# Node rows loaded behind the first two adjacency loads, and their query sums spread over two groups, in a two-layer graph attention kernel

## The chip, the cores and the metric

The kernel runs on all eight cores of one Trainium2 chip. Each core owns 512 of the 4096 nodes. A core has five engines that run side by side: TensorE (PE in the profile, with PEld for its weight loads), VectorE (DVE), ScalarE (ACT), GpSimd (POOL) and SyncE (SP), and 16 DMA engines that serve the queues of all of them. The metric is the device time of the slowest core in microseconds (us), as the median over runs.

## The reference

Two layers of graph attention over the same dense adjacency matrix, each with a residual and a layer norm. A row's attention weight is a softmax over its neighbours, of a leaky ReLU of the sum of a query term and a key term.

```
def _L0_gnn_ref(item_embs, entity_embs, adj, W, a):
    Wh = item_embs @ W
    We = entity_embs @ W
    scores = (Wh @ a1)[:, None] + (We @ a2)[None, :]
    e = jnp.where(scores > 0, scores, ALPHA * scores)
    e = jnp.where(adj > 0, e, NEG_BIG)
    attention = jax.nn.softmax(e, axis=1)
    entity_emb_weighted = attention @ entity_embs
    h_prime = entity_emb_weighted + item_embs
    return jax.nn.elu(h_prime)
...
x = _layernorm(x + _L0_gnn_ref(x, L0_gnn_entity_embs, adj, L0_gnn_W, L0_gnn_a), axis=-1)
x = _layernorm(x + _L1_gnn_ref(x, adj, L1_gnn_W, L1_gnn_a), axis=-1)
```

x is 4096 x 64 in f32 and adj is 4096 x 4096 in int32. The second layer has the same shape of work with other weights.

## The kernel before

Every core computes the first layer for all 4096 queries and the second for its own 512. The queries stand in G = 8 groups of 512 (GT = 4 tiles of 128 each), the keys in T = 32 tiles of 128. One step k is one key tile against one group: group n = k // 32, tile jt = k % 32; 256 steps make the first layer, 32 more the second. In a step VectorE writes a masked score (`score_step`, line 863) into one of five banks, TensorE adds a row to the bank (`fill`, line 1228), ScalarE takes the exponential (`exp_step`, line 556), and TensorE uses the result twice (`use`, line 1246; `count`, line 1259). TensorE's program puts four or eight steps together: three fills, four uses, three fills, the counts, two fills, four uses.

The adjacency of a group comes in a load of four chunks of eight key tiles (`load`, line 358, on POOL's DMA queue): a chunk is 8 x 128 x 512 values, 2 MiB read as int32 and 1 MiB written as bf16. There are three slots (SLOTS = 3), so loads 0, 1 and 2 are issued at the start, and load g + 3 when group g has been scored and the guard pass of group g + 1 is far enough along. All chunks stand in one queue, in order.

Before group g can start, TensorE makes a guard pass over its whole adjacency (`guard_sums`, line 1201: 32 matmuls, eight to a chunk, each chunk waited for by the semaphore `chunk_in`). The guard pass for group 0 runs before the first step. That for group 1 runs in TensorE's order at step 16 of group 0, that for group 2 at step 16 of group 1, and those for groups 3 to 7 at step 4 of the group before. TensorE runs its instructions in order: while a guard pass waits for a chunk, all fills and uses behind it wait too. VectorE then works the guard sums up (`guard`), which needs the columns s_over and s_rest of that group's tiles.

These columns come from the query sums. For group 0 they are made before the first step from the rows x of group 0. For the other groups `other_queries` multiplies 8 tiles of x at a time by the query weights (line 725) and reduces them (line 730), into the tile `attended`, which is not yet in use then, and at the end writes the offsets s_over and s_rest for all 28 tiles at once (lines 741 and 742). It is a generator: `next(others)` runs one piece of it behind the scores of the steps in OTHERS_AT.

SP's queue brings the weights, the entities (values, 1 MiB), nodes_T for group 0 (transposed rows of one group, 128 KiB), x of group 0, nodes_T for group 1, then x of the other seven groups (896 KiB) once chunk 2 of load 0 is in, and then nodes_T for groups 2 to 7, each when a half of its buffer is free.

Of the kernel before, what the change touches and what calls it, by code (L numbers as in the profile page):

```python
# [5 lines left out]
ALU = mybir.AluOpType  # L6
ACT = mybir.ActivationFunctionType
AX = mybir.AxisListType
# [21 lines left out]
CHUNKS = 4  # L30


def two_attention_layers(nc, adj, entities, nodes, nodes_T, weights_of_layers, out):

    _, T, F = nodes.shape
    N = T * P
    B = out.shape[0]
    GT = B // P
# [22 lines left out]
    OWN_ROWS_AT, OWN_AT = 15, 16  # L61
    EXP_NEG_AT = 25
    WEIGHTS_AT = 15
    OTHERS_AT = (5, 7, 9, 11, 13, 15, 17, 19, 21)
    ATTENDED_ROWS_AT, ROWS_AT = T - 1, (5, 10)
    LAST_ACC_AT, LAST_DEN_AT = 2, 4
    LAST_ROWS_AT, LAST_AT = (3, 7), 9
# [3 lines left out]
    with ExitStack() as ctx:  # L71
        def sb(name, shape, dt):
            return ctx.enter_context(nc.sbuf_tensor(name, shape, dt))
# [4 lines left out]
        def sem(name):  # L78
            return ctx.enter_context(nc.semaphore(name))
# [3 lines left out]
        x = sb("x", [P, T, F], F32)  # L83
# [34 lines left out]
        s_col = sb("s_col", [P, T + GT], F32)  # L118
# [34 lines left out]
        values_in = sem("values_in")  # L153
        first_nodes_in = sem("first_nodes_in")
        nodes_in = sem("nodes_in")
        chunk_in = [[sem(f"chunk_in{s}_{c}") for c in range(CHUNKS)] for s in range(SLOTS)]
        nodes_T_in = [sem(f"nodes_T_in{i}") for i in range(2)]
        query_weights_done = sem("query_weights_done")
# [90 lines left out]
        def s_use(n):  # L249
            return 2 * n  # L250
# [17 lines left out]
        def over(row, count):  # L268
            return row.unsqueeze(1).to_broadcast([P, count, F])
# [47 lines left out]
        @block.sync  # L317
        def _(sp):
            def load_nodes_T(g):

                h = g % 2 * HALF
                sp.dma_start(nodes_T_sb[h:h + HALF, :], nodes_T[g]).then_inc(nodes_T_in[g % 2], 16)

            sp.dma_start(w_sb[:, :], weights_of_layers).then_inc(weights_in, 16)
            sp.dma_start(values[0][:, :, :], entities).then_inc(values_in, 16)
            load_nodes_T(0)
            sp.dma_start(x[:, 0:GT, :], nodes[:, 0:GT, :]).then_inc(first_nodes_in, 16)
            load_nodes_T(1)

            sp.wait_ge(chunk_in[0][CHUNKS - 2], 16)  # L330
            sp.dma_start(x[:, GT:T, :], nodes[:, GT:T, :]).then_inc(nodes_in, 16)
            for g in range(2, G):
                sp.wait_ge(rows_spread, s_use(g - 2) + 1)
                load_nodes_T(g)

            sp.wait_ge(normed, G + 1)
            sp.dma_start(out.rearrange("(p t) f -> p t f", t=GT),
                         values[0][:, OWN, :]).then_inc(stored, 16)
            sp.wait_ge(stored, 16)
# [199 lines left out]
        def _(act):  # L539
# [81 lines left out]
            def square_last(n, rows):  # L621


                act.wait_ge(mean_made, n - G + 2)
                _, room = last_room(n if n < G else LAST)
                for t in range(GT):
                    last = nc.scalar.activation(room[:, t, :], rows[:, t, :], ACT.Square, scale=0.125,
                                                bias=last_stats[:, 2, t:t + 1],
                                                accum_out=last_stats[:, 5, t:t + 1])
                last.then_inc(squared, 1)  # L630
# [65 lines left out]
        def _(dve):  # L696
            steps = [0]

            def step(ins):
                ins.then_inc(dve_step, 1)  # L700
                steps[0] += 1
                return steps[0]
# [8 lines left out]
            few_products = attended[:, :, :, :].rearrange("p m t (h f) -> p (m t h) f", f=F)  # L711
# [6 lines left out]

            def other_queries():

                room = few_products.shape[1] // 2
                dve.wait_ge(nodes_in, 16)
                for first in range(GT, T, room):
                    tiles = slice(first, min(first + room, T))
                    at = step(dve.tensor_tensor(few_products[:, 0:tiles.stop - first, :], x[:, tiles, :],
                                                over(w_all[:, 0, QUERIES, :], tiles.stop - first),
                                                ALU.mult))
                    yield
                    dve.wait_ge(dve_step, at)
                    at = step(dve.tensor_reduce(s_col[:, tiles],  # L730
                                                few_products[:, 0:tiles.stop - first, :],
                                                AX.X, ALU.add))
                    yield
                    dve.wait_ge(dve_step, at)
                offsets(0, slice(GT, T))
                yield

            def offsets(layer, tiles):

                s = s_col[:, tiles]  # L740
                step(dve.tensor_scalar(s_over[:, tiles], s, span[:, layer, 5:6], None, ALU.subtract))
                step(dve.tensor_scalar(s_rest[:, tiles], s, SLOPE * UNIT, shift[:, layer:layer + 1],
                                       ALU.mult, ALU.subtract))
# [387 lines left out]
            for k in range(STEPS):  # L1131
# [3 lines left out]
                if k == 0:  # L1135
                    others = other_queries()
                if k in OTHERS_AT:
                    next(others, None)
# [357 lines left out]
```

## Time and profile before

| what | value |
|---|---|
| runs of the kernel before | 363.47, 362.57, 363.38 us, median 363.38 |
| profiled execution, its own time | 363.97 us |
| its span (first to last instruction, slowest core, core 0) | 361.7 us |
| spans of cores 0 to 7 | 361.7, 358.8, 358.2, 360.7, 357.5, 358.4, 360.6, 356.0 us |
| busy on core 0: PE, DVE, ACT, POOL | 310.1 (86%), 281.1 (78%), 212.4 (59%), 170.4 (47%) us |
| chain that ended last, by engine | PE 52%, DVE 18%, issue 12%, DMA 9%, POOL 4%, ACT 2% |

Around the span of the profiled execution lie 2.3 us of launch and end (363.97 - 361.7). The chain is the path of work followed back from the last instruction; shares of busy time are means over the whole span. Group 0 starts only when all of load 0 is in, so the first 37 us of the span are of another kind than the rest.

### The profile page before, as it was taken

What the parts mean: (1) busy time and instruction counts of PE and PEld (TensorE: products, weight loads), DVE (VectorE), ACT (ScalarE), POOL (GpSimd) and SP (SyncE); (2) the same over time, 40 slices, a digit from 0 to 9 for tenths busy, and PEclk for the clock granted to TensorE, in tenths of its full rate; (3) what the DMA queues carried; (4) which work ended last, traced back from release to release, by engine and by line L of the source; (5) the groups of instructions that cost most, each with busy time, mean ns of one, the idle gap of its engine ahead of it and who ended that gap; (6) DMA issues with size and microseconds to landing.
All of it is one profiled execution on the core that took longest, in us unless ns stands there. A gap on an engine that the chain in (4) does not pass through costs nothing.

```text
span 361.7 us, 5590 instructions; the slowest of 8 cores (356.0 to 361.7 us)
## 1 busy us (share of the span) xinstructions
PE 310.1 (86%) x1938; PEld 90.7 (25%) x1938; DVE 281.1 (78%) x541; ACT 212.4 (59%) x377; POOL 170.4 (47%) x250
## 2 busy tenths in 40 slices
PE   3341498799999999999999999999999899987990
PEld 2100122122222322322232232223222222322340
DVE  2690298288879699789879978997999889787624
ACT  0020255369568676776867667676778655575542
POOL 8860000020347456847675584846556575732001
PEclk9999999899999999999999999999999999999896
DMA  7999999999999993998599399800000000000000
GB/s 156 176 178 181 202 175 174 169 171 181 172 166 176 162 168 70 158 165 148 84 156 162 80 169 155 144 1 2 0 3 0 0 3 0 2 0 0 3 0 15
DMA packets 5995, 37.28 MB, mean 103 GB/s; under 512 B 720, under 2 KB 1104, under 8 KB 1744
## 3 DMA queue, kind: packets, MB, share of 16 engines
q0 software_dynamic: 4608, 33.56, 56.4%
q1 hardware_dynamic: 1360, 3.38, 3.6%
q8 instruction: 15, 0.25, 0.3%
q14 instruction: 12, 0.10, 0.1%
HBM read 70.35 MB, written 0.13 MB: 195 GB/s over the span
## 4 chain that ended last, share of the span: by engine, by line
PE 52%; DVE 18%; issue 12%; DMA 9%; POOL 4%; ACT 2%; another core or an unknown queue 1%; POOLq 0%; DVEq 0%; ACTq 0%
PE acc L1246 24%; PE sums L1259 12%; DVE score L863 12%; DMA edges<-in_adj_dram 9%; PE score L1228 7%; PE sums L1201 3%; PE acc L1219 2%; PE acc L1201 1%; ACT probs L556 1%; DVE u_whole L832 1%; PE acc L1280 1%; DVE heights L821 1%; DVE heights L825 1%; DVE u_wide L840 1%
## 5 line engine op out<-in xcount | busy, mean ns | idle before, releaser
L863 DVE SCALAR_TENSOR_TENSOR score<-s_row,nd_col,edges 128x512 f32<-128x512 f32 x288 | 222.7, 820 | 31.2 <-ACT probs L556 29.7
L556 ACT ACTIVATE probs<-score,d_col 128x512 f32<-128x512 f32 x288 | 182.2, 688 | 87.9 <-PE score L1228 87.7
L1246 PE MATMUL acc<-probs,values 128*64 128x512 f32 x576 | 143.4, 617 | 0.0
L1259 PE MATMUL sums<-probs,den_ones 128*9 128x512 f32 x576 | 70.7, 603 | 0.0
L1228 PE MATMUL score<-u_rows,ones_b 32*128 32x512 bf16 x288 | 52.3, 395 | 10.6 <-DVE score L863 9.8
L1246 PEld LDWEIGHTS acc<-probs,values 128*64 128x64 f32 x576 | 35.6, 138 | 60.0 <-issue 50.1
L358 POOL DMA_DIRECT2D edges<-in_adj_dram x32 | 17.9, 569 | 63.0 <-DVE score L863 62.2
L1228 PEld LDWEIGHTS score<-u_rows,ones_b 32*128 32x128 bf16 x288 | 13.2, 91 | 89.0 <-DVE score L863 59.0
L410 POOL TENSOR_TENSOR tmp_a<-value_sum,dens 128x256 f32<-128x256 f32 x7 | 5.1, 729 | 46.3 <-issue 30.1
L1201 PE MATMUL sums<-edges,guard_weights 128*8 128x512 bf16 x192 | 13.4, 419 | 13.5 <-DMA edges<-in_adj_dram 11.4
L1259 PEld LDWEIGHTS sums<-probs,den_ones 128*9 128x9 f32 x576 | 12.0, 91 | 30.1 <-issue 30.1
L501 POOL TENSOR_TENSOR last_stats<-last_stats,half_neg 128x4 f32<-128x4 f32 x2 | 2.6, 1280 | 33.9 <-DVE last_stats L948 33.9
L610 ACT COPY sums_sb<-sums 128x512 f32<-128x512 f32 x11 | 6.6, 601 | 18.3 <-PE sums L1201 15.4
L791 DVE TENSOR_REDUCE found<-acc 128x32 f32<-128x128 f32 x10 | 2.9, 287 | 17.9 <-PE acc L1219 17.9
L1310 PE MATMUL acc<-nodes_T_sb,query_weights 64*128 64x512 f32 x16 | 9.9, 701 | 6.7 <-DMA nodes_T_sb<-in_nodes_T_dram 6.7
L573 ACT ACT_TABLE_LOAD x1 | 1.3, 1283 | 19.2 <-DVE shift L765 19.2
L582 ACT CAST u_rows<-acc 128x512 bf16<-128x512 f32 x10 | 5.8, 583 | 11.1 <-PE acc L1325 11.1
L437 POOL TENSOR_TENSOR stats<-stats,half_neg 128x4 f32<-128x4 f32 x7 | 10.0, 1430 | 0.6
L1201 PE MATMUL acc<-edges,guard_weights 128*8 128x512 bf16 x96 | 6.2, 385 | 3.7 <-DMA edges<-in_adj_dram 3.7
L1201 PEld LDWEIGHTS sums<-edges,guard_weights 128*8 128x8 bf16 x192 | 4.0, 86 | 21.3 <-DMA edges<-in_adj_dram 13.9
L1219 PE MATMUL acc<-ident,sums_sb 128*128 128x128 f32 x48 | 8.3, 299 | 1.0 <-ACT sums_sb L610 1.0
L424 POOL TENSOR_SCALAR tmp_a<-tmp_a 128x256 f32<-128x256 f32 x7 | 4.2, 603 | 9.1 <-ACT tmp_a L614 9.0
(200 smaller groups left out, 288.0 us busy)
## 6 DMA issues: line engine op xcount, KB each, us to landing
edges<-in_adj_dram POOLq DMA_DIRECT2D x32, 1024.0 KB, 26.3
values<-in_entities_dram SPq DMA_DIRECT2D x1, 1024.0 KB, 8.1
nodes_T_sb<-in_nodes_T_dram SPq DMA_DIRECT2D x8, 128.0 KB, 10.1
x<-in_nodes_dram SPq DMA_DIRECT2D x1, 896.0 KB, 14.6
x<-in_nodes_dram SPq DMA_DIRECT2D x1, 128.0 KB, 18.5
out_dram<-values SPq DMA_DIRECT2D x1, 128.0 KB, 1.7
w_sb<-n_weights_of_layers_dram SPq DMA_DIRECT2D x1, 98.0 KB, 2.1
```

What stands on the lines that cost most here:

```text
L358: pool.dma_start(edges[:, g % SLOTS, c * CT:(c + 1) * CT, :], adj[g, c]).then_inc(chunk_in[g % SLOTS][c], 16)
L437: mine(pool.tensor_tensor(stats[:, 1, :], stats[:, 3, :], half_neg[:, :], ALU.pow))
L556: nc.scalar.activation(probs[:, k % PROBS, :], score[k % BANKS][:, :], ACT.Exp, bias=d_col[:, layer_of(n), jt:jt + 1], scale=BIG).then_inc ...
L582: nc.scalar.copy(u_rows[:, m % 2, :], row_bank(m)[:, :]).then_inc(rows_kept, 1)
L610: nc.scalar.copy(sums_sb[:, :, :], by_tile(rows[:, :])).then_inc(sums_kept, 1)
L863: dve.scalar_tensor_tensor(out=score[k % BANKS][:, :], in0=s_row[:, n % 2, :], scalar=nd8_col[:, layer_of(n), jt:jt + 1], in1=edges[:, edg ...
L1201: last = pe.matmul(guard_bank(m)[q * QUAD:q * QUAD + WINDOWS, :], guard_weights[:, min(part, 1), jt, :], edges[:, edge_slot(n), jt, :], st ...
L1219: last = pe.transpose(by_tile(sums_out(c)[:, :])[:, t, :], sums_sb[:, t, :], ident[:, :])
L1228: pe.matmul(score[k % BANKS][:, :], ones_b[r:r + QUAD, :], u_rows[r:r + QUAD, m % 2, :], start=False, stop=True, skip_group_check=True).th ...
L1246: ins = pe.matmul(acc[m % 2][h:h + HALF, :], values[layer_of(n)][:, jt, :], probs[:, k % PROBS, :], start=k < first_step(m) + 2, stop=k >= ...
L1259: last = pe.matmul(sums[q * QUAD:q * QUAD + WINDOWS + 1, :], den_ones[:, :], probs[:, (b * QUADS + q) % PROBS, :], start=b * QUADS == firs ...
L1310: pe.matmul(row_bank(n)[:, :], query_weights[h:h + HALF, :], nodes_T_sb[h:h + HALF, :], start=True, stop=True).then_inc(rows_spread, 1)
```

## The change

SP now waits for the last chunk of load 0 (instead of its third), then brings x of groups 1 and 2 alone, then nodes_T for group 1; waits for the last chunk of load 1; then brings x of groups 3 to 7 under a semaphore of its own, `rest_nodes_in`; and only then turns to nodes_T for groups 2 to 7. `other_queries` has twelve pieces instead of nine: each of four ranges of tiles (8, 8, 8 and 4) is multiplied, reduced, and has its offsets written by itself. The pieces stand behind steps 9, 12 and 15 of group 0 (groups 1 and 2) and behind steps 2 to 16 of group 1 (groups 3 to 7); before, all nine stood behind steps 5 to 21 of group 0. The products use the second half of `attended`, since the first is in use from step 8 of group 1.

```diff
-    OTHERS_AT = (5, 7, 9, 11, 13, 15, 17, 19, 21)
+    OTHERS_AT = (9, 12, 15, T + 2, T + 4, T + 6, T + 8, T + 10, T + 12, T + 14, T + 15, T + 16)
...
             sp.dma_start(x[:, 0:GT, :], nodes[:, 0:GT, :]).then_inc(first_nodes_in, 16)
+
+            sp.wait_ge(chunk_in[0][CHUNKS - 1], 16)
+            sp.dma_start(x[:, GT:3 * GT, :], nodes[:, GT:3 * GT, :]).then_inc(nodes_in, 16)
             load_nodes_T(1)
-
-            sp.wait_ge(chunk_in[0][CHUNKS - 2], 16)
-            sp.dma_start(x[:, GT:T, :], nodes[:, GT:T, :]).then_inc(nodes_in, 16)
+            sp.wait_ge(chunk_in[1][CHUNKS - 1], 16)
+            sp.dma_start(x[:, 3 * GT:T, :], nodes[:, 3 * GT:T, :]).then_inc(rest_nodes_in, 16)
             for g in range(2, G):
                 sp.wait_ge(rows_spread, s_use(g - 2) + 1)
                 load_nodes_T(g)
...
                 dve.wait_ge(nodes_in, 16)
                 for first in range(GT, T, room):
+                    if first == GT + room:
+                        dve.wait_ge(rest_nodes_in, 16)
                     tiles = slice(first, min(first + room, T))
-                    at = step(dve.tensor_tensor(few_products[:, 0:tiles.stop - first, :], x[:, tiles, :],
+                    here = few_products[:, room:room + tiles.stop - first, :]
+                    at = step(dve.tensor_tensor(here, x[:, tiles, :],
...
-                    at = step(dve.tensor_reduce(s_col[:, tiles],
-                                                few_products[:, 0:tiles.stop - first, :],
-                                                AX.X, ALU.add))
+                    at = step(dve.tensor_reduce(s_col[:, tiles], here, AX.X, ALU.add))
                     yield
                     dve.wait_ge(dve_step, at)
-                offsets(0, slice(GT, T))
-                yield
+                    offsets(0, tiles)
+                    yield
```

SP's queue from its first load on, before (the names are buffer<-source, the sizes partitions x elements):

```order
L324 DMA w_sb<-in_weights_of_layers_dram 128x196
L325 DMA values<-in_entities_dram 128x2048
L322 DMA nodes_T_sb<-in_nodes_T_dram 64x512
L327 DMA x<-in_nodes_dram 128x256
L322 DMA nodes_T_sb<-in_nodes_T_dram 64x512
L331 DMA x<-in_nodes_dram 128x1792
L322 DMA nodes_T_sb<-in_nodes_T_dram 64x512 x6
```

and the same queue of the changed program:

```order
L325 DMA w_sb<-in_weights_of_layers_dram 128x196
L326 DMA values<-in_entities_dram 128x2048
L323 DMA nodes_T_sb<-in_nodes_T_dram 64x512
L328 DMA x<-in_nodes_dram 128x256
L331 DMA x<-in_nodes_dram 128x512
L323 DMA nodes_T_sb<-in_nodes_T_dram 64x512
L334 DMA x<-in_nodes_dram 128x1280
L323 DMA nodes_T_sb<-in_nodes_T_dram 64x512 x6
```

The one x transfer of 1792 elements has become one of 512 and one of 1280, and nodes_T for group 1 stands between them; all that follows on this queue stands behind the second.

VectorE around the middle of group 0, before (line 863 is a score, 725 and 730 a piece of the query sums):

```order
L863 SCALAR_TENSOR_TENSOR score<-s_row,nd_col,edges 128x512
L725 TENSOR_TENSOR attended<-x,w_all 128x512
L863 SCALAR_TENSOR_TENSOR score<-s_row,nd_col,edges 128x512 x2
L730 TENSOR_REDUCE s_col<-attended 128x8
L863 SCALAR_TENSOR_TENSOR score<-s_row,nd_col,edges 128x512 x2
L725 TENSOR_TENSOR attended<-x,w_all 128x512
L863 SCALAR_TENSOR_TENSOR score<-s_row,nd_col,edges 128x512 x2
L730 TENSOR_REDUCE s_col<-attended 128x8
L863 SCALAR_TENSOR_TENSOR score<-s_row,nd_col,edges 128x512 x2
```

and VectorE of the changed program, from step 28 of group 0 into group 1 (lines 732, 737, 746 and 747 are the multiply, the reduction and the two offsets):

```order
L868 SCALAR_TENSOR_TENSOR score<-s_row,nd_col,edges 128x512 x7
L732 TENSOR_TENSOR attended<-x,w_all 128x512
L868 SCALAR_TENSOR_TENSOR score<-s_row,nd_col,edges 128x512 x2
L737 TENSOR_REDUCE s_col<-attended 128x8
L868 SCALAR_TENSOR_TENSOR score<-s_row,nd_col,edges 128x512 x2
L746 TENSOR_SCALAR s_over<-s_col,span 128x8
L747 TENSOR_SCALAR s_rest<-s_col,shift 128x8
L868 SCALAR_TENSOR_TENSOR score<-s_row,nd_col,edges 128x512 x2
L732 TENSOR_TENSOR attended<-x,w_all 128x512
```

The pieces have moved from between the scores of group 0 to between those of group 1, where there were scores alone.

## Rows read from the trace of the kernel before

**Rows 1.** The page: share of 16 DMA engines busy, 40 slices of the span.
```profile
DMA  7999999999999993998599399800000000000000
```
**Rows 2.** The chain, first 80 us: start, length, what.
```profile
3.11 33.66 DMA edges<-in_adj_dram
...
62.08 3.62 another core or an unknown queue
```
**Rows 3.** TensorE's timeline, core 0: start, length; guard passes (L1201) and one group of fills.
```profile
36.81 1.03 PE L1201 MATMUL sums<-edges,guard_weights 128*8 128x512 bf16 x8 [6.11 <-DMA edges<-in_adj_dram]
...
60.62 1.47 PE L1201 MATMUL acc<-edges,guard_weights 128*8 128x512 bf16 x24
65.75 0.76 PE L1201 MATMUL acc<-edges,guard_weights 128*8 128x512 bf16 x8 [3.66 <-DMA edges<-in_adj_dram]
...
83.12 0.39 PE L1228 MATMUL score<-u_rows,ones_b 32*128 32x512 bf16 x3
...
97.37 1.90 PE L1201 MATMUL acc<-edges,guard_weights 128*8 128x512 bf16 x32
...
117.19 1.90 PE L1201 MATMUL sums<-edges,guard_weights 128*8 128x512 bf16 x32
```
**Rows 4.** SP's queue, timeline: start and length of an issue.
```profile
29.65 0.33 SPq L331 DMA_DIRECT2D x<-in_nodes_dram  x1
30.02 165.97 SPq L322 DMA_DIRECT2D nodes_T_sb<-in_nodes_T_dram  x6
```
**Rows 5.** The page: DMA issues of SP, KB each, median us to landing.
```profile
nodes_T_sb<-in_nodes_T_dram SPq DMA_DIRECT2D x8, 128.0 KB, 10.1
x<-in_nodes_dram SPq DMA_DIRECT2D x1, 896.0 KB, 14.6
x<-in_nodes_dram SPq DMA_DIRECT2D x1, 128.0 KB, 18.5
```
**Rows 6.** POOL's queue, timeline: issue of the last chunk of loads 2 and 3.
```profile
23.91 0.56 POOL L358 DMA_DIRECT2D edges<-in_adj_dram  x1
...
79.16 0.54 POOL L358 DMA_DIRECT2D edges<-in_adj_dram  x1
```
**Rows 7.** The tile edges in a window around each of these two issues.
```profile
DMA to landing us min/median/max: 66.8/66.8/66.8
...
DMA to landing us min/median/max: 38.8/38.8/38.8
```
**Rows 8.** VectorE's groups by shape, 43 to 62 us: busy us, mean ns.
```profile
L725 DVE TENSOR_TENSOR attended<-x,w_all 128x512 f32<-128x512 f32 x3 | 2.1, 684 | 0.0
L730 DVE TENSOR_REDUCE s_col<-attended 128x8 f32<-128x512 f32 x3 | 2.0, 680 | 0.0
L725 DVE TENSOR_TENSOR attended<-x,w_all 128x256 f32<-128x256 f32 x1 | 0.4, 417 | 0.0
...
L741 DVE TENSOR_SCALAR s_over<-s_col,span 128x28 f32<-128x28 f32 x1 | 0.2, 231 | 0.0
```
**Rows 9.** Windows, core 0: us, busy of PE, PEld, DVE, ACT, POOL; clock, DMA, GB/s.
```profile
80.93:88.05 7.12, 7.12 (x46) 2.02 (x45) 6.07 (x9) 5.94 (x11) 0.00 (x0) 1.00 1.02 177
88.05:95.18 7.13, 7.13 (x47) 2.02 (x46) 5.60 (x12) 5.37 (x9) 0.00 (x0) 1.00 1.02 175
65.75:68.00 2.25, 2.25 (x19) 0.49 (x23) 0.13 (x1) 0.92 (x2) 0.00 (x0) 0.57 1.00 167
```
**Rows 10.** VectorE's timeline: the first scores of group 1 (steps 32 to 35).
```profile
77.97 2.75 DVE L863 SCALAR_TENSOR_TENSOR score<-s_row,nd_col,edges 128x512 f32<-128x512 f32 x4 [0.94 <-ACT s_row L573]
```
**Rows 11.** Spans and mean granted clock by core.
```profile
core 0: 361.7 us, clock 0.983
core 1: 358.8 us, clock 0.950
...
core 3: 360.7 us, clock 0.945
```
**Rows 12.** TensorE's guard passes on core 1.
```profile
65.08 0.60 PE L1201 MATMUL acc<-edges,guard_weights 128*8 128x512 bf16 x8 [2.35 <-DMA edges<-in_adj_dram]
95.11 1.90 PE L1201 MATMUL acc<-edges,guard_weights 128*8 128x512 bf16 x32
...
117.06 0.60 PE L1201 MATMUL sums<-edges,guard_weights 128*8 128x512 bf16 x8 [0.66 <-DMA edges<-in_adj_dram]
```
**Rows 13.** The guard pass for group 3 on core 2.
```profile
113.73 1.90 PE L1201 MATMUL sums<-edges,guard_weights 128*8 128x512 bf16 x32
```

More of the change, by code:

```diff
@@ L155, in two_attention_layers @@
         nodes_in = sem("nodes_in")
+        rest_nodes_in = sem("rest_nodes_in")
         chunk_in = [[sem(f"chunk_in{s}_{c}") for c in range(CHUNKS)] for s in range(SLOTS)]
```

## The prediction, made before the changed kernel was run

> **What bounds the kernel now.** I read the page's slices of DMA work first, then the chain of waits over the first 80 us, then TensorE's guard passes one by one, then the issue and the landing of chunks, and last the same passes on other cores.
>
> The DMA engines are busy without a break up to about slice 15 of 40, some 130 us into the span [rows 1]. In the chain the first 37 us are one transfer, load 0, and at 62 us there is a second wait of 3.62 us whose releaser the chain can't name [rows 2]. TensorE's rows name it: the guard pass for group 1 starts at 60.62, does three chunks, and stands still for 3.66 us until the last chunk of load 1 is in, at 65.75 [rows 3]. After that core 0 shows no wait of TensorE for a chunk: the pass for group 2 (97.37) and that for group 3 (117.19) run through in 1.90 us each [rows 3]. Elsewhere TensorE is busy throughout (7.12 of 7.12 us and 7.13 of 7.13 in two stretches of group 1 [rows 9]), so what TensorE loses in a guard pass is lost for the whole span.
>
> So two landings matter at the start, and a third has to be looked for: how near is the next chunk to being late? The last chunk of load 3 is issued at 79.16 and lands 38.8 us later, at 117.96 [rows 6, 7]. The pass that needs it reaches its last eight matmuls at 117.19 + 1.90 - 0.60 = 118.49 (0.60 is what eight cost in a pass that had to wait [rows 3, 12]). **The margin is 0.5 us.** On core 1 it is already gone: its pass waits 0.66 us for that chunk [rows 12]. This is what I take to decide the case.
>
> **The change, part by part.** *x of groups 3 to 7 and nodes_T for group 2 leave the stretch before the last chunk of load 1.* Load 1 took 65.75 - 36.81 = 28.94 us; load 2, with nothing of x beside it, from 65.75 to 23.91 + 66.8 = 90.71, that is 24.96 us, or 6.24 a chunk [rows 3, 6, 7]. The difference, 4.0 us, is x's, and with it what x cost the last chunk of load 0: that one came 36.81 - 29.65 = 7.16 us after the third (SP's wait ended with the third, at 29.65 [rows 4]), 0.9 more than 6.24. So 896 KB of x cost between 4.9 us by these two loads and, by bytes, 896 / 2048 x 6.24 = 2.7 us (a chunk reads 2048 KB). The 640 KB that leave are worth 2.0 to 3.5 us, and nodes_T's 128 KB by bytes 0.4. I take 2.6 of a span from 2.3 to 3.9, near the lower end, since the upper charges every unevenness of the two loads to x. The last chunk of load 1 then lands at 63.15.
>
> *Load 0.* Its last chunk loses x's 0.9 and nodes_T(1)'s 0.4 and lands 1.3 us sooner, at 35.5; group 0 starts by that much sooner. *VectorE in group 0.* The first product stood between the scores of steps 5 and 6, when TensorE waited for them, and cost 0.68 [rows 8]; it goes. TensorE thus reaches the missing chunk at 62.09 - 1.3 - 0.6 = 60.2 and waits until 63.15. Neither gain counts by itself, since TensorE waits for the chunk in any case; both would count only if the chunk came before 60.2.
>
> *The first x piece*, 256 KB, is issued at 35.5. SP's transfers of 128 KB land after 10.1 us in the median and one of 896 KB after 14.6 [rows 5], so this one lands between 45.6 and 50.1. VectorE wants it after step 9. Behind its wait stand the scores from step 10 on, and a delay here is covered by TensorE's 2.9 us before 63.15. I cost it at nothing; nodes_T(1) behind it is used by TensorE only near the end of group 0.
>
> *x of groups 3 to 7*, 640 KB, is issued at 63.15 and, at 14.6 us as for 896 KB, lands at 77.75. VectorE wants it after step 34: steps 32 to 35 began at 77.97 and took 2.75 [rows 10], so step 34 ended at 80.0, less 2.6 is 77.4. A wait of 0.35 us; scores from step 35 on queue behind it, and TensorE first wants step 35 at 83.12 [rows 3], 80.5 after the shift. Covered.
>
> *VectorE in group 1* gets nine pieces: two products and two reductions of 0.68, two small ones of 0.42, three pairs of offsets of some 0.4 (the second of a pair runs over into the first, each is 0.23): 4 x 0.68 + 2 x 0.42 + 3 x 0.4 = 4.8 us [rows 8], over 14 steps. VectorE was idle 1.05 and 1.53 us in two eight-step stretches there [rows 9], so 14 steps hold 2.3. Over by 2.5. It starts with a lead: step 35 is scored at 80.72 and wanted at 83.12, 2.4 us [rows 3, 10]. Between no loss (the lead covers it) and 2.5 (no lead is left by then) I take 0.5, nearest the lead.
>
> *Load 3.* The order in the queues is the only thing that changes. By the time its last chunk lands, the same bytes have gone through the same busy engines [rows 1] as before: loads 0 to 3, all of x, nodes_T for groups 0 to 4. It lands at 118.0 as before. TensorE comes there 2.6 - 0.5 = 2.1 us sooner, at 116.4, and waits 1.6 us. From there on all is as before.
>
> The Trainium skill (DMA: Bandwidth & Descriptors, section Queues, rings and completion order) says that a DMA engine takes turns between the queues that have work for it, a packet at a time. By that rule a transfer on SP's queue is always paid for out of POOL's chunks, wherever it is put, so bytes moved behind load 1 are taken from loads 2 and 3. The trace agrees, with load 1 at 28.94 us beside x and load 2 at 24.96 without. The sum by that rule is the one below, against 2.1 us if the moved bytes cost loads 2 and 3 nothing.
>
> **The sum, core 0:** 2.6 (chunk of load 1) - 0.5 (VectorE in group 1) = 2.1, of which 118.49 - 117.96 = 0.5 goes through the guard pass for group 3. The profiled execution has a span of 361.7 and a time of 363.97: it would be 361.2 and 363.5. It lies 0.6 above the median of the runs, so the median goes from 363.38 to **362.9**. Core 0 stays the slowest: core 3 has 360.7, core 1, with nothing to gain, 358.8 [rows 11].
>
> **The rivals.** *The whole gain comes through.* It needs load 3 to land in time. For this speaks that core 0's chunk is late among its neighbours: core 2 ran its pass from 113.73 without a break, so there the chunk was in by 115.0 [rows 13]. Had core 0's come before 116.4, all 2.1 us would count: 361.3. Against it: both cores whose rows show it late, 0 and 1, have it at 117 to 118.
>
> *The wait in the guard pass for group 3 costs the clock.* After core 0's wait of 3.66 us the granted clock was 0.57 in the mean of the next 2.25 us, partly at 1.2 GHz instead of 2.4; after core 1's wait of 2.35 it needs 30.03 us to the next pass, core 0 31.62 [rows 3, 9, 12]. The price of a fall is thus 1.6 us. If the shorter wait at group 1 (2.95) doesn't bring it, TensorE comes to group 3 at 116.4 - 1.6 = 114.8 and waits 3.2 us there. The sum is then -0.5 + 1.6 = +1.1: 364.5. It decides if the clock falls in that wait, as it did in core 0's 3.66. The Trainium skill (TensorE: Matmul & The Clock Gate, Part 1) has it that an idle TensorE falls back to half its clock and gets it back by work; the two cores' rows agree with that.
>
> *Slower: VectorE stops for x in group 1.* If x of groups 3 to 7 takes as long as SP's slowest here, 18.5 us [rows 5], it lands at 81.65. The scores from step 35 on queue behind; step 35 is ready at 81.65 + 0.68 + 0.7 = 83.0 instead of 80.5, 2.5 us late, and with the lead gone the pieces' 2.5 are lost in full: 5.0. TensorE comes to group 3 at 118.49 - 2.6 + 5.0 = 120.9, the span grows by 2.4: 365.8. It delays TensorE from a landing after 16 us on, and makes the kernel slower once the two losses exceed 2.6.
>
> **How the numbers follow.** About 0.3% (1.1 us) is what a measurement of this kernel tells from no change. The sum as it stands 0.45 (same); the whole gain 0.37 (faster); the clock 0.11 (at the edge: half same, half slower); VectorE 0.07 (slower). So faster 0.37, same 0.50, slower 0.13. The whole gain with its bounds is 2.3 to 3.9 less 0 to 2.5; I reach to its middle, 361.1. Above, the clock's 364.5 is taken in and VectorE's 365.8 left out: 361.1 to 364.6.
>
> **What would show it.** In the guard pass for group 1 the last chunk arrives near 63.2, after a wait that is still there. In the pass for group 3 there is a wait for a chunk on core 0 and on most others, which was not there on core 0 before; the chunk lands at about 118 as before. VectorE has no wait for x of more than a few tenths, and its stretches in group 1 are full. It would be wrong if load 3 lands sooner, if TensorE's clock falls in group 3, or if the fills of group 1 wait for scores by more than 1 us.

## The result, and the profile after

The changed kernel takes 362.55 us in the median of 18 runs (361.01 to 363.39), the kernel before 363.35 in 18 (362.22 to 364.92). The ratio over all runs is 0.9971, with a 95% interval of 0.9957 to 0.9985 (the two medians alone give 0.9978). That is 0.8 us faster, just within the 0.3% that the prediction took for no change. The forecast was 362.9, 0.5 us faster. The size came out near; of the way to it, half was as written.

The profiled execution has a span of 360.4 us. First TensorE's guard passes on core 0, against [rows 3] (start and length in us, what, and the wait before it):

```profile
35.65 1.03 PE L1206 MATMUL sums<-edges,guard_weights 128*8 128x512 bf16 x8 [4.76 <-DMA edges<-in_adj_dram]
...
58.67 1.47 PE L1206 MATMUL acc<-edges,guard_weights 128*8 128x512 bf16 x24
62.10 0.60 PE L1206 MATMUL acc<-edges,guard_weights 128*8 128x512 bf16 x8 [1.95 <-DMA edges<-in_adj_dram]
96.25 1.90 PE L1206 MATMUL acc<-edges,guard_weights 128*8 128x512 bf16 x32
116.07 1.90 PE L1206 MATMUL sums<-edges,guard_weights 128*8 128x512 bf16 x32
```

Load 0 ends 1.2 us sooner and load 1 3.7 us sooner (62.10 against 65.75). At the pass for group 2 only 1.1 us is left of that (96.25 against 97.37), and the same at the pass for group 3 (116.07 against 117.19). From load 1 to the pass for group 2 core 0 now needs 34.15 us, where it needed 31.62 and core 1 30.03 [rows 3, 12]. So some 2.5 us is lost within group 1, and 4.1 against core 1 of the kernel before, which kept its clock.

The chain of waits over the first 100 us of core 0 says where (start, length, what):

```profile
36.59 25.46 another core or an unknown queue
62.05 0.02 issue
62.07 14.94 DMA x<-in_nodes_dram
77.01 0.02 issue
77.03 0.69 DVE attended L732
...
80.36 0.39 PE score L1233
80.75 3.17 PE sums L1264 x16
```

The transfer of x for groups 3 to 7 stands on it for 14.94 us, from the landing of load 1 to VectorE's first product in group 1. VectorE's timeline there, and TensorE's fills of steps 35, 36 and 37:

```profile
72.74 2.08 DVE L868 SCALAR_TENSOR_TENSOR score<-s_row,nd_col,edges 128x512 f32<-128x512 f32 x3 [0.94 <-ACT s_row L576]
77.03 0.69 DVE L732 TENSOR_TENSOR attended<-x,w_all 128x512 f32<-128x512 f32 x1 [2.21 <-DMA x<-in_nodes_dram]
```
```profile
78.45 0.39 PE L1233 MATMUL score<-u_rows,ones_b 32*128 32x512 bf16 x1 [0.50 <-DVE score L868]
79.11 0.39 PE L1233 MATMUL score<-u_rows,ones_b 32*128 32x512 bf16 x1 [0.28 <-DVE score L868]
80.36 0.39 PE L1233 MATMUL score<-u_rows,ones_b 32*128 32x512 bf16 x1 [0.87 <-DVE score L868]
```

VectorE stands 2.21 us for x behind step 34; the scores behind it come late, and TensorE waits 0.50 + 0.28 + 0.87 = 1.65 us for three of them. In the window that follows, the granted clock is 0.58 in the mean, so most of it at 1.2 GHz instead of 2.4 (the column after the five engines; the last two are the DMA share and GB/s):

```profile
77.00:80.68 3.68, 2.04 (x10) 0.34 (x6) 3.65 (x6) 2.71 (x5) 0.00 (x0) 1.00 1.04 197
80.68:84.74 4.06, 4.06 (x21) 1.20 (x21) 4.06 (x9) 0.69 (x1) 0.00 (x0) 0.58 1.05 175
```

TensorE had been idle 1.64 of the 3.68 us before (busy 2.04), and the fall costs more than a microsecond: the counts take 3.17 us in the chain where later ones take 1.83. Core 0 isn't alone: seven of the eight cores (all but core 5) stop for x there, for 0.48 to 2.21 us. The eight need 31.65 to 34.15 us from load 1 to the pass for group 2, where they needed 30.03 to 31.72 before; the longest, on cores 0, 3 and 6, are those where the clock falls behind the stop.

On other cores the second half of the prediction is what shows. Core 1, against [rows 12], and core 2, against [rows 13]:

```profile
62.34 0.60 PE L1206 MATMUL acc<-edges,guard_weights 128*8 128x512 bf16 x8 [1.11 <-DMA edges<-in_adj_dram]
93.99 1.90 PE L1206 MATMUL acc<-edges,guard_weights 128*8 128x512 bf16 x32
...
116.56 0.60 PE L1206 MATMUL sums<-edges,guard_weights 128*8 128x512 bf16 x8 [1.28 <-DMA edges<-in_adj_dram]
```
```profile
113.37 1.47 PE L1206 MATMUL sums<-edges,guard_weights 128*8 128x512 bf16 x24
116.70 0.60 PE L1206 MATMUL sums<-edges,guard_weights 128*8 128x512 bf16 x8 [1.86 <-DMA edges<-in_adj_dram]
```

Four of the eight cores (1, 2, 4 and 5) stop in the pass for group 3 for the last chunk of load 3, for 0.49 to 1.86 us; before, one of eight did. Core 1 comes to its last eight matmuls at 116.56 instead of 117.06: of the 2.74 us that load 1 came sooner there (62.34 against 65.08), 0.5 is left.

Core 0 does not stop there. Its last chunk of load 3 is issued at 73.92 and lands 41.9 us later, at 115.8, where it landed at 117.96 before [rows 6, 7]:

```profile
73.92 0.54 POOL L361 DMA_DIRECT2D edges<-in_adj_dram  x1
DMA to landing us min/median/max: 41.9/41.9/41.9
```

Read like this on each core (issue plus time to landing), the last chunk of load 1 lands at 64.4 us before and 61.7 after in the mean of the eight, that of load 3 at 115.5 before and 115.9 after.

SP's transfers of x, against [rows 5]:

```profile
x<-in_nodes_dram SPq DMA_DIRECT2D x1, 640.0 KB, 14.9
x<-in_nodes_dram SPq DMA_DIRECT2D x1, 256.0 KB, 11.9
```

Spans and clocks of the cores that [rows 11] named:

```profile
core 0: 360.4 us, clock 0.949
core 1: 358.0 us, clock 0.959
...
core 3: 356.9 us, clock 0.984
```

### The profile page after: what moved, and what is told of

It reads as the page before. It is cut to its first block, busy times and chain, and to the rows that moved or that the text cites. A ratio compares the mean times of both kernels' runs of the same rounds, so it can differ in the third digit from the quotient of the medians.

```text
span 360.4 us, 5597 instructions; the slowest of 8 cores (356.9 to 360.4 us)
## 1 busy us (share of the span) xinstructions
PE 309.2 (86%) x1938; PEld 91.0 (25%) x1938; DVE 283.0 (79%) x547; ACT 212.5 (59%) x377; POOL 169.2 (47%) x250
## 4 chain that ended last, share of the span: by engine, by line
PE 45%; DVE 16%; DMA 13%; issue 12%; another core or an unknown queue 7%; POOL 4%; ACT 2%; POOLq 0%; SPq 0%; DVEq 0%; ACTq 0%
PE acc L1251 20%; PE sums L1264 11%; DVE score L868 10%; DMA edges<-in_adj_dram 9%; PE score L1233 6%; DMA x<-in_nodes_dram 4%; PE sums L1206 3%; PE acc L1224 1%; ACT probs L559 1%; PE acc L1285 1%; DVE u_whole L837 1%; PE acc L1206 1%; DVE heights L826 1%; DVE heights L830 1%
## 5 line engine op out<-in xcount | busy, mean ns | idle before, releaser
L1264 PE MATMUL sums<-probs,den_ones 128*9 128x512 f32 x576 | 71.5, 610 | 0.0
L1206 PE MATMUL sums<-edges,guard_weights 128*8 128x512 bf16 x192 | 12.6, 399 | 11.1 <-DMA edges<-in_adj_dram 10.6
L425 POOL TENSOR_TENSOR values<-values,x 128x256 f32<-128x256 f32 x7 | 7.7, 1107 | 0.6
## 6 DMA issues: line engine op xcount, KB each, us to landing
x<-in_nodes_dram SPq DMA_DIRECT2D x1, 640.0 KB, 14.9
```

Source lines behind the costliest of these rows:

```text
L425: mine(pool.tensor_tensor(to, to, here, ALU.add))
L1206: last = pe.matmul(guard_bank(m)[q * QUAD:q * QUAD + WINDOWS, :], guard_weights[:, min(part, 1), jt, :], edges[:, edge_slot(n), jt, :], st ...
L1264: last = pe.matmul(sums[q * QUAD:q * QUAD + WINDOWS + 1, :], den_ones[:, :], probs[:, (b * QUADS + q) % PROBS, :], start=b * QUADS == firs ...
```

## The experiments

After the result I held this: the change brings load 1 some 2.7 us forward and gives it back at two places, VectorE's stop in group 1 and the landing of load 3, which can't come sooner since the same bytes stand ahead of it. The rival: the stop in group 1 alone sets the time, and without it most of the 2.7 us would show. The experiments ran on three other chips, on which the kernel before took 364.95, 364.92 and 363.69 us; each ratio is to the kernel before on its own chip. The changed kernel itself ran only on the second of them, so a version on the first or third is set against its ratio from another chip. Beside the slowest core I give the mean over the eight cores' spans in all compared runs, and how far the eight lie apart within a run (their standard deviation, called the spread).

| kernel | median, us | ratio (95%) | mean of cores, before, us | mean of cores, us | spread in a run, us |
|---|---|---|---|---|---|
| pieces six steps later | 365.37 | 1.0009 (0.9985 to 1.0033) | 360.69 | 360.16 | 1.74 |
| pieces alone | 365.31 | 1.0005 (0.9986 to 1.0024) | 360.69 | 360.94 | 1.30 |
| 640 KB more | 369.06 | 1.0098 (1.0065 to 1.0131) | 360.69 | 363.89 | 1.68 |
| x of groups 4 to 7 behind load 3 | 366.46 | 1.0033 (1.0008 to 1.0058) | 360.69 | 359.57 | 2.75 |
| the changed kernel again | 364.37 | 0.9970 (0.9947 to 0.9994) | 361.07 | 359.99 | 1.44 |
| first part of the loads back | 364.02 | 0.9969 (0.9945 to 0.9994) | 361.07 | 359.83 | 1.28 |
| both: first part back, 4 to 7 behind load 3 | 365.71 | 1.0006 (0.9977 to 1.0035) | 361.07 | 359.41 | 2.59 |
| first part back, pieces two steps later | 363.66 | 0.9997 (0.9978 to 1.0017) | 359.55 | 358.90 | 1.66 |
| first part back, 6 and 7 behind load 3 | 363.65 | 0.9995 (0.9973 to 1.0017) | 359.55 | 357.22 | 2.73 |

The kernel before has a spread of 1.24, 1.32 and 1.30 us on the three chips.

**Pieces six steps later.**

```
-    OTHERS_AT = (9, 12, 15, T + 2, T + 4, T + 6, T + 8, T + 10, T + 12, T + 14, T + 15, T + 16)
+    OTHERS_AT = (9, 12, 15, T + 8, T + 10, T + 12, T + 14, T + 16, T + 18, T + 20, T + 21, T + 22)
```

> The changed kernel with the nine pieces for groups 3 to 7 six steps later in group 1 (behind steps 8 to 22 instead of 2 to 16); the loads are untouched. In the changed kernel's profile core 0 lost some 4 us in group 1 (34.15 us from the guard pass for group 1 to that for group 2, where 30.03 is the least that any core needed before), 2.2 of it VectorE's wait for x behind step 34. My theory, that the landing of load 3 holds the pass for group 3: VectorE's wait for x goes, TensorE comes to the pass for group 3 up to 2.5 us sooner on cores 0, 3 and 6 and waits there until about 115.9; the ratio to the kernel before stays within 0.002 of the changed kernel's 0.9971. The rival, that VectorE's stop in group 1 is what now sets the time: 1.5 to 2.5 us faster than the changed kernel, a ratio of 0.990 to 0.993.

Measured: 1.0009, 0.4% above the changed kernel's 0.9971: more than the 0.2% that my theory allowed (the two intervals meet at 0.9985), and the other way from the rival, whose 0.990 to 0.993 lies outside the interval. Core 0's guard passes:

```profile
62.39 0.60 PE L1206 MATMUL acc<-edges,guard_weights 128*8 128x512 bf16 x8 [1.76 <-DMA edges<-in_adj_dram]
92.43 1.90 PE L1206 MATMUL acc<-edges,guard_weights 128*8 128x512 bf16 x32
113.04 1.47 PE L1206 MATMUL sums<-edges,guard_weights 128*8 128x512 bf16 x24
117.78 0.60 PE L1206 MATMUL sums<-edges,guard_weights 128*8 128x512 bf16 x8 [3.27 <-DMA edges<-in_adj_dram]
...
150.02 1.90 PE L1206 MATMUL sums<-edges,guard_weights 128*8 128x512 bf16 x32
```

Group 1 is back at 30.04 us on core 0 (92.43 - 62.39), its loss is gone, and all of it returns as a wait for load 3: all eight cores stop there, for 0.69 to 3.74 us. After core 0's wait of 3.27 us the way to the next pass is 32.24 us, where core 1 in the changed kernel needs 30.54 after 1.28 (147.10 - 116.56): longer by the price of a fall of the clock (granted 0.75 and 0.50 in the next two stretches of about 2 us). Core 7 pays it too, after 3.74 us; the other six, with 0.69 to 2.58 us, do not. So the stop in group 1 alone doesn't set the time, and removing it only moves the wait to load 3.

**Pieces alone.**

```
-            sp.wait_ge(chunk_in[0][CHUNKS - 1], 16)
-            sp.dma_start(x[:, GT:3 * GT, :], nodes[:, GT:3 * GT, :]).then_inc(nodes_in, 16)
             load_nodes_T(1)
-            sp.wait_ge(chunk_in[1][CHUNKS - 1], 16)
-            sp.dma_start(x[:, 3 * GT:T, :], nodes[:, 3 * GT:T, :]).then_inc(rest_nodes_in, 16)
+            sp.wait_ge(chunk_in[0][CHUNKS - 2], 16)
+            sp.dma_start(x[:, GT:T, :], nodes[:, GT:T, :]).then_inc(nodes_in, 16)
...
```

> The kernel before with its loads as they were (x of groups 1 to 7 in one transfer behind chunk 2 of load 0, nodes_T for group 1 ahead of it) and only the twelve pieces moved. It sizes what the pieces cost in group 1 when x is long there. My theory (0.5 us, 2.5 at most, part of it under the wait for load 3 on some cores): ratio 1.000 to 1.004, the way from the pass for group 1 to that for group 2 longer by 0.5 to 1.5 us. The rival, that the pieces' work itself, not the wait for x, makes the loss of 4 us: the way is longer by 2.5 us or more and the ratio 1.004 to 1.008.

Measured: 1.0005. With x long there, the way from load 1 to the pass for group 2 is 31.7 to 33.0 us over the eight cores, all of which waited 3.5 to 5.3 us for load 1 and pay for the clock as core 0 did before with 31.62. The 0.1 to 1.4 us above that (0.7 in the mean) are at most the price of the pieces' work, and less where the clock stays low for longer: between 71 and 73 us core 0, with 33.00, is granted 0.50, core 1, with 31.78, is granted 1.00. Where the clock does not fall at all, as on core 0 of the run above, group 1 takes 30.04 us with all nine pieces in it, against 30.03 before without them. So the loss on core 0 of the changed kernel is the wait for x and the clock behind it, not the work.

**640 KB more.**

```
...
             sp.dma_start(x[:, 3 * GT:T, :], nodes[:, 3 * GT:T, :]).then_inc(rest_nodes_in, 16)
+            sp.dma_start(spare[:, :, :], nodes[:, 3 * GT:T, :]).then_inc(spare_in, 16)
```

> The changed kernel with one more transfer of the same 640 KB behind x of groups 3 to 7, into a tile that nothing reads. My theory: the last chunk of load 3 lands 2.0 to 3.0 us later (117.9 to 118.9 instead of 115.9 in the mean of the cores), nearly all cores wait for it, and the kernel is 1.5 to 2.5 us slower than the changed one: ratio 1.001 to 1.004. The rival, that VectorE's stop in group 1 sets the time: no more than 0.7 us slower than the changed kernel, ratio 0.997 to 0.999.

Measured: 1.0098, more than either expected. Between the last chunks of load 1 and load 3 lie 57.8 us in the mean of the eight cores (57.1 to 58.5), against 55.1 in the run with the pieces later: 2.7 us for 640 KB, near the 2.6 that the prediction put on 640 KB and nodes_T. All eight cores stop in the pass for group 3, for 1.56 to 5.49 us. Core 2:

```profile
114.28 1.47 PE L1209 MATMUL sums<-edges,guard_weights 128*8 128x512 bf16 x24
...
120.81 1.02 PE L1209 MATMUL sums<-edges,guard_weights 128*8 128x512 bf16 x8 [5.06 <-DMA edges<-in_adj_dram]
153.44 1.90 PE L1209 MATMUL sums<-edges,guard_weights 128*8 128x512 bf16 x32
```

Its last eight matmuls take 1.02 us instead of 0.60, and the way to the next pass is 32.63 us instead of 30.54: the granted clock is 0.50 before they start and in the next 4 us, so behind this wait the clock is gone as well. Six of the eight cores pay for it like this, and the mean of the cores lies 3.7 us above that of the run with the pieces later (363.89 against 360.16), more than the 2.7 of the bytes. That bytes ahead of load 3 are paid for in the pass for group 3 is shown; the rival (0.7 us at most) is out.

**x of groups 4 to 7 behind load 3.**

```
+            sp.dma_start(x[:, 3 * GT:4 * GT, :], nodes[:, 3 * GT:4 * GT, :]).then_inc(nodes_in[1], 16)
+            for g in range(2, 4):
+                sp.wait_ge(rows_spread, s_use(g - 2) + 1)
+                load_nodes_T(g)
+            sp.wait_ge(chunk_in[0][CHUNKS - 1], 32)
+            sp.dma_start(x[:, 4 * GT:T, :], nodes[:, 4 * GT:T, :]).then_inc(nodes_in[2], 16)
...
+    OTHERS_AT = (9, 12, 15, T + 8, T + 11, T + 14, 3 * T + 1, 3 * T + 3, 3 * T + 6, 3 * T + 8, 3 * T + 10, 3 * T + 13)
```

> The changed kernel with x of groups 4 to 7 (512 KB) moved again, behind the last chunk of load 3, where the queue has nothing to do for some 5 us later on; group 3 alone comes behind load 1. The pieces for group 3 stand behind steps 8, 11 and 14 of group 1, those for groups 4 to 7 in group 3 behind steps 1 to 13, with a tile of their own for the products. My theory: load 3 lands 1.6 to 2.0 us sooner (about 114.1), VectorE has no wait for x, and the kernel is 1.3 to 2.0 us faster than the changed one: ratio 0.991 to 0.994. If the landing of load 3 holds nothing and the stop in group 1 is all, the same ratio comes out as for the run with the pieces later. If the pieces in group 3 lengthen VectorE's chain there, it is no faster than the changed kernel.

Measured: 1.0033 instead of the 0.991 to 0.994 that I expected. From load 1 to load 3 lie 52.8 us in the mean of the cores, 2.3 fewer than with the pieces later, and the mean over the spans falls by 1.1 us to 359.57. But the slowest core, which is the time, is 0.33% slower than before. The eight cores of a run lie apart by 2.75 us instead of 1.24, and neighbours (0 and 1, 2 and 3, and so on) pull in opposite directions: they differ by 3.9 us in the mean of the runs, by 1.5 in the kernel before.

The pieces now in group 3 have a price as well, the one that the expectation named. Core 0, which does not stop in the pass for group 3, needs 32.52 us from there to the pass for group 4, where core 0 of the changed kernel needs 31.83 (147.90 - 116.07):

```profile
113.87 1.90 PE L1210 MATMUL sums<-edges,guard_weights 128*8 128x512 bf16 x32
146.39 1.90 PE L1210 MATMUL sums<-edges,guard_weights 128*8 128x512 bf16 x32
```

These 0.7 us fall on every core (31.21 to 31.22 us after a short stop instead of 30.54). Taken off the median, they leave 365.8, still above the 364.95 of the kernel before on this chip, so they are one part of the miss; the rest goes with the spread.

**The changed kernel again, and the first part of the loads back.** The first is the changed kernel without an edit; the second is

```
-            sp.wait_ge(chunk_in[0][CHUNKS - 1], 16)
+            load_nodes_T(1)
+            sp.wait_ge(chunk_in[0][CHUNKS - 2], 16)
             sp.dma_start(x[:, GT:3 * GT, :], nodes[:, GT:3 * GT, :]).then_inc(nodes_in, 16)
-            load_nodes_T(1)
```

> The changed kernel itself, unaltered, so that it stands beside the other two on one chip with the span of every core in every run. My theory: in the mean over the cores it is 0.5 us or more faster than the kernel before, and the slowest core gains less or nothing where the cores of one run lie further apart; ratio 0.997 to 1.001. If the change is a gain in its own right on any chip, 0.9957 to 0.9985 again.

> The changed kernel with the first part of its loads as before: nodes_T for group 1 ahead, and x of groups 1 and 2 behind chunk 2 of load 0 instead of its last chunk. The rest (x of groups 3 to 7 behind load 1, the twelve pieces) stays. My theory: load 0 ends some 0.5 to 1.3 us later, TensorE still waits for the last chunk of load 1, which lands where it does in the changed kernel, so the time is that of the changed kernel within 0.2%; VectorE waits less for the first x. The rival, that the early start of group 0 carries the gain: 0.7 us or more slower than the changed kernel.

Measured: 0.9970 and 0.9969. The gain of the changed kernel came out again on another chip (its median is 0.55 us lower, 364.37 against 364.92, the mean over the cores 1.1). Its first part, the wait for the last chunk of load 0, shows no worth: group 0 may start sooner, but TensorE waits for load 1 in any case. What is worth something is the 640 KB that leave load 1.

**Both together.** The kernel with x of groups 4 to 7 behind load 3, with the same edit as the last one.

> The kernel with x of groups 4 to 7 behind load 3, which was 1.1 us faster in the mean of the cores and slower in the slowest core, now with the first part of the loads as before. If the changed order at the start is what drives the two cores of a pair apart, the cores of one run lie as close as in the kernel before (a standard deviation of 1.2 to 1.4 us instead of 2.75) and the slowest core gains about 1 us: ratio 0.995 to 0.998. If what drives them apart is that load 3 no longer holds both, they lie apart as before (2.5 us or more) and the ratio is 1.002 to 1.005.

Measured: 1.0006, with a spread of 2.59 us and a mean over the cores 1.7 us below the kernel before. The order at the start isn't what drives neighbours apart: the spread is that of the second case that I expected, though the ratio lies below its 1.002 (which the interval takes in).

**Two more on the first part back: pieces two steps later, and x of groups 6 and 7 alone behind load 3.**

```
...
+    OTHERS_AT = (9, 12, 15, T + 4, T + 6, T + 8, T + 10, T + 12, T + 14, T + 16, T + 17, T + 18)
...
```
```
...
+            sp.dma_start(x[:, 3 * GT:6 * GT, :], nodes[:, 3 * GT:6 * GT, :]).then_inc(nodes_in[1], 16)
...
+            sp.wait_ge(chunk_in[0][CHUNKS - 1], 32)
+            sp.dma_start(x[:, 6 * GT:T, :], nodes[:, 6 * GT:T, :]).then_inc(nodes_in[2], 16)
...
+    OTHERS_AT = (9, 12, 15, T + 4, T + 6, T + 8, T + 10, T + 12, T + 14, 3 * T + 2, 3 * T + 6, 3 * T + 10)
```

> The kernel with the first part of the loads as before (ratio 0.9969), with the nine pieces of group 1 two steps later (behind steps 4 to 18), so that x of groups 3 to 7 has some 1.7 us more to land. My theory: VectorE's wait for x in group 1 falls from 0.6 to 2.4 us to under 1 us, TensorE comes to the guard pass for group 3 some 1 us sooner and gives most of it back there, waiting for load 3: ratio 0.995 to 0.998. If the stop in group 1 set the time: 0.993 to 0.995.

> The same loads at the start, x of groups 3 to 5 (384 KB) behind load 1 and of groups 6 and 7 (256 KB) behind load 3, with their three pieces in group 3. My theory: load 3 lands some 0.8 us sooner, so the mean over the cores is 0.3 to 0.8 us below that of the kernel with 640 KB behind load 1; if cores drift apart as soon as load 3 no longer holds them all, their spread lies between 1.3 and 2.6 us and the slowest core gains nothing: ratio 0.996 to 0.999. If they stay together: 0.993 to 0.996.

Measured: 0.9997 and 0.9995, both a little above what I expected and neither better than the changed kernel on the chips where that ran. With the pieces two steps later VectorE waits 0.3 us at most for x, and all eight cores stop in the pass for group 3, for 1.31 to 2.87 us: the stop has moved, as with six steps. Group 1 then takes 30.03 us on core 1, no more than without the pieces:

```profile
61.02 0.60 PE L1206 MATMUL acc<-edges,guard_weights 128*8 128x512 bf16 x8 [0.82 <-DMA edges<-in_adj_dram]
91.05 1.90 PE L1206 MATMUL acc<-edges,guard_weights 128*8 128x512 bf16 x32
```

With less x ahead of load 3 the mean over the cores falls by 2.3 us and the slowest core stays where it was. In that run's profile the parting of neighbours can be seen to start. Core 2 and core 3, in the 8 us in which 384 KB of x stand beside load 2 (the last column is GB/s):

```profile
66.00:74.00 8.00, 8.00 (x48) 2.13 (x46) 6.95 (x17) 5.41 (x10) 2.03 (x4) 1.00 1.03 158
```
```profile
66.00:74.00 8.00, 8.00 (x48) 2.21 (x46) 6.99 (x15) 5.61 (x10) 2.13 (x4) 1.00 1.05 212
```

and their passes for group 3:

```profile
111.68 1.47 PE L1210 MATMUL sums<-edges,guard_weights 128*8 128x512 bf16 x24
115.48 1.03 PE L1210 MATMUL sums<-edges,guard_weights 128*8 128x512 bf16 x8 [2.33 <-DMA edges<-in_adj_dram]
147.58 1.90 PE L1210 MATMUL sums<-edges,guard_weights 128*8 128x512 bf16 x32
```
```profile
110.68 1.90 PE L1210 MATMUL sums<-edges,guard_weights 128*8 128x512 bf16 x32
142.56 1.90 PE L1210 MATMUL sums<-edges,guard_weights 128*8 128x512 bf16 x32
```

Core 3 gets 212 GB/s and core 2 158, for the same work. The one runs through the pass for group 3, the other stops 2.33 us there and pays for the clock (granted 0.50 in the 2 us from 115.40; 32.10 us to the next pass against 30.54); 5.0 us lie between them at the pass for group 4. In the same way 0 went ahead of 1 (210 against 160 GB/s), 5 of 4 (205 against 157) and 7 of 6 (217 against 159). Why one of two neighbours gets more, and why it happens when less of x stands there, no run tells.

No version here is shown to beat the changed kernel; the one with the first part back is as fast on the same chip.

## Why the prediction was right or wrong, point by point

- **Load 1 sooner by 2.6 us: right.** 3.7 on core 0, 2.7 on core 1, some 2.7 in the mean of the eight cores (the resumed passes for group 1, before and after). The wait in the pass for group 1 is still there on all cores, for 0.81 to 2.21 us.
- **Load 0 sooner by 1.3 us, worth nothing by itself: right.** 1.2 us on core 0, 0.7 in the mean of the eight; and with that part undone the ratio is 0.9969 instead of 0.9970.
- **The first x piece at no cost: right for the time, wrong for the wait.** VectorE waits 0.75 us for it on core 0. It hides under TensorE's wait for load 1, as the prediction had it.
- **x of groups 3 to 7, a wait of 0.35 us, covered: wrong.** The transfer took what I gave it, 14.9 us for 14.6. What I mis-sized is when VectorE would want it: I moved its place in group 1 by the 2.6 us of load 1 (to 77.4), but VectorE came to it at 74.8, since load 1 gained 3.7 on core 0 and the clock didn't fall behind the shorter wait, which is worth another 1.6. The transfer moved with the landing that it waits for; VectorE's work moved by that and by the clock. The wait is 2.21 us, and TensorE pays 1.65 for it and a fall of the clock. This is the rival "VectorE stops for x in group 1", with a landing at 77.0 instead of the 79.2 (16 us) from which I said it would delay TensorE.
- **The pieces' work in group 1, 0.5 us: too much.** Where neither x nor the clock comes into it, the nine pieces cost nothing: group 1 takes 30.04 us on core 0 with the pieces six steps later and 30.03 on core 1 with the pieces two steps later, against 30.03 before without them. That is the end of the range at which VectorE's lead covers them.
- **Load 3 lands as before and takes back what is left: right in the mean of the cores, wrong on core 0.** In the mean of the eight it lands at 115.9 instead of 115.5, with load 1 2.7 us sooner: from the one to the other lie 54.2 us instead of 51.1. But I took core 0's 117.96 for what would come again, though on six other cores of that trace it landed at 114.2 to 115.3. In the changed kernel core 0's came at 115.8 and its pass ran through from 116.07, so the 1.6 us that I had it wait there are nothing; the stop shows on cores 1, 2, 4 and 5, at 115.6 to 116.7, where the kernel before had one such core. One late landing in one profile was that run's, not that core's. That what stands ahead of load 3 sets its landing is shown by the 640 KB, which are paid for, and by the pieces moved away, whose gain comes back as a wait.
- **The clock in the pass for group 3: it happened, on one core.** Core 2 needs 32.14 us to the next pass (148.84 - 116.70) after 1.86 us of waiting, core 1 30.54 after 1.28. I had priced the fall right, at 1.6, but tied it to a wait as long as core 0's 3.66. The length of the wait doesn't decide it here: core 1 of the kernel before waited 2.35 us and kept its clock [rows 12], core 2 here waited 1.86 and lost it. Two us behind that wait it is granted half the clock while TensorE is busy throughout:

```profile
118.70:120.70 2.00, 2.00 (x6) 0.24 (x2) 1.11 (x2) 1.19 (x3) 0.00 (x0) 0.50 1.02 168
```

- **The sum.** 0.5 us forecast, 0.8 measured in the median, 1.3 on core 0 (361.7 to 360.4). That the size came near is luck on core 0: the sum took 0.5 off in group 1 and 1.6 at load 3, where the traces show 2.5 and nothing. Over the eight cores both places take their part: in the mean of the two profiled executions they are 2.7 us ahead after load 1, 0.9 at the pass for group 3 and 0.3 at that for group 4. One execution of each kernel can't say where the 0.8 us of the slowest core comes from.

## What to carry to other kernels

When transfers stand in one busy stream, moving bytes behind the first deadline moves them ahead of the next one: list every later landing with its margin, since the gain ends where the first of these margins is used up. A transfer that waits for a landing arrives late for work that comes sooner for another reason too, so place the work by the transfer's issue plus its landing time, not by the old order shifted. And where the time is that of the slowest core, look at the mean and the spread of the cores apart: three versions here gained 1.1 to 2.3 us in the mean and nothing, or less than nothing, in the time.

## What the runs showed of the hardware

- Neighbouring cores can move unequal amounts in the same time: cores 3 and 2 with 384 KB of x behind load 1 moved 212 against 158 GB/s for 8 us, and their spans are 353.4 and 360.0 us for the same work. In that window the two cores of each of the four pairs together moved 362 to 376 GB/s, in the changed kernel 362 to 379, so the pair's sum stays and only its parts differ. Whether a pair draws on one common limit, no run here tests. With 640 KB of x behind load 1, in the changed kernel, cores 2 and 3 moved alike, 181 GB/s each:

```profile
66.00:74.00 8.00, 8.00 (x48) 2.12 (x46) 6.95 (x17) 5.40 (x10) 1.94 (x4) 1.00 1.03 181
```
```profile
66.00:74.00 8.00, 8.00 (x47) 2.12 (x46) 6.12 (x14) 6.02 (x10) 2.12 (x4) 1.00 1.01 181
```

- TensorE's clock fell on core 0 of the changed kernel behind three short waits (0.50, 0.28 and 0.87 us) rather than one long one: granted 1.00 in the 3.68 us that hold them and 0.58 in the next 4.06.
- The chips differ by up to twice what the change is worth: the kernel before took 363.35, 363.69, 364.92 and 364.95 us on four of them.
